# Second layer of a two-layer cross-attention block: weighted values in banks 3 and 4, with the second half's scores between them

## The edit

The weighted values of half k now go to bank 3 or 4, and each half waits for its own two quarters of the transposed probabilities. The scores of the second half of sequence s + 1 are issued between the two halves' weighted values. They wait for the eviction of all the transposed probabilities, no longer for that of the weighted values. Waits for the former users of banks 3 and 4 are added. ScalarE evicts both halves of the attention in a row, runs the exponentials of both halves in a row, then copies the second half of the values, and applies the relu last, in every step.

```diff
+AV_BANKS = (3, 4)
...
 def scores1(f, k):
-                elif k == 0:
-                    pe.wait_ge(e["pt_out"], 4 * (f - 1) + 2)
                 else:
-                    pe.wait_ge(e["at_out"], 2 * f)
+                    pe.wait_ge(e["pt_out"], 4 * (f - 1) + 2 + 2 * k)
...
 def weigh_values1(m, p, k):
                 pe.wait_ge(e["v_out"], 2 * (m + 1))
-                pe.wait_ge(e["pt_out"], 4 * m + 3 + k)
+                pe.wait_ge(e["pt_out"], 4 * m + 2 + 2 * k)
+                if k == 0:
+                    at_least(pe, e["ht_out"], m - 1)
+                    pe.wait_ge(a["x1t_out"], B)
+                else:
+                    at_least(pe, e["y_ready"], m)
+                pieces_out()
...
-                        mm = nc.tensor.matmul(ps[half(u), 6 + k, i * S:(i + 1) * S], ...
+                        mm = nc.tensor.matmul(ps[half(u), AV_BANKS[k], i * S:(i + 1) * S], ...
...
 def up1(m):
+                pe.wait_ge(e["at_out"], 2 * (upto_last(m + 2) - 1) + 1)
...
 TensorE, step1(s):
                     weigh_values1(s, p, 0)
+                if active(s + 1):
+                    scores1(s + 1, 1)
+                if active(s):
+                    weigh_values1(s, p, 1)
+                if tiles:
+                    pe.wait_ge(e["at_out"], 2 * (s + 1))
                 for n in tiles[2:3]:
                     positions(n, s + LAG, (4, 3))
-                if active(s):
-                    weigh_values1(s, p, 1)
...
                     values(s + 1, 0)
-                for n in tiles[4:5]:
-                    positions(n, s + LAG, (4, 3))
-                if active(s + 1):
-                    scores1(s + 1, 1)
-                for n in tiles[5:6]:
+                for n in tiles[4:6]:
                     positions(n, s + LAG, (4, 3))
...
 ScalarE, step1(s):
                 if active(s):
-                    evict_attn(s, e, (0,))
+                    evict_attn(s, e, (0, 1))
                 for n in tiles[2:3]:
                     evict_positions(n, (4, 3))
-                if active(s):
-                    evict_attn(s, e, (1,))
...
-                if active(s + 1) and tiles:
+                if active(s + 1):
                     exps(s + 1, 1, e)
-                if active(s - 1) and not tiles:
-                    relu(s - 1)
-                if active(s + 1):
                     evict_values(s + 1, 1 - p, 1)
-                if active(s + 1) and not tiles:
-                    exps(s + 1, 1, e)
                 for n in tiles[7:8]:
                     evict_positions(n, (4, 3))
-                if active(s - 1) and tiles:
+                if active(s - 1):
                     relu(s - 1)
```

More of the change, by code:

```diff
@@ L564, in weigh_values1 @@
                 pe.wait_ge(e["v_out"], 2 * (m + 1))
-                pe.wait_ge(e["pt_out"], 4 * m + 3 + k)
+                pe.wait_ge(e["pt_out"], 4 * m + 2 + 2 * k)
[5 more added lines that the diff above has]
+                pieces_out()
                 for i in range(4):
                     for u in range(2):
-                        mm = nc.tensor.matmul(ps[half(u), 6 + k, i * S:(i + 1) * S], VA1[p][:, 2 * (4 * k + i) + u, :],
+                        mm = nc.tensor.matmul(ps[half(u), AV_BANKS[k], i * S:(i + 1) * S], VA1[p][:, 2 * (4 * k + i) + u, :],
                                               PT[:, 2 * (4 * k + i) + u, :], start=True, stop=True)
@@ L781, in evict_attn @@
                     act.wait_ge(s["pv_ready"], 2 * m + k + 1)
-                    nc.scalar.copy(AT[:, 4 * k:4 * k + 4, :], ps[:, (k if s is a else 6 + k), :].rearrange("c (n q) -> c n q", n=4)).then_inc(s["at_out"], 1)
+                    nc.scalar.copy(AT[:, 4 * k:4 * k + 4, :], ps[:, (k if s is a else AV_BANKS[k]), :].rearrange("c (n q) -> c n q", n=4)).then_inc(s["at_out"], 1)
             def evict_k(f):
```

## The computation

```python
q, k, v, r = x @ Wq, ctx @ Wk, ctx @ Wv, pos @ Wr          # 16 heads of 64
ac = einsum('bqnd,bcnd->bnqc', q + content_bias, k)
bd = rel_shift(einsum('bqnd,brnd->bnqr', q + position_bias, r))
ef = where(segment, e1, e0)                                # of q + segment_bias
probs = softmax((ac + bd + ef) / 8 - 1e30 * mask)
attn = einsum('bnqc,bcnd->bqnd', probs, v)
ffn_in = layernorm(attn @ Wo + x)
out = layernorm(relu(ffn_in @ W1 + b1) @ W2 + b2 + ffn_in)
```

## The kernel as it stood

| what | us |
|---|---|
| time, median of 3 runs | 349.18 (348.61 to 349.95) |
| time of the profiled execution | 349.07 |
| span in the profile, slowest core | 347.2 (cores 344.3 to 347.2) |
| busy PE (TensorE matmul) | 295.6 (85%) |
| busy DVE (VectorE) | 242.0 (70%) |
| busy ACT (ScalarE) | 213.4 (61%) |
| busy POOL (GpSimd) | 131.0 (38%) |

### One profiled run, no edit

The page is one execution under the profiler, slowest core; times in us unless marked ns, Lnnn a source line. Parts: engine busy times, 40 slices in busy tenths (PEclk is TensorE's granted clock), DMA queues, the critical chain, the costliest instruction groups (busy, mean ns, idle before and its releaser), DMA issues.

```text
span 347.2 us, 6056 instructions; the slowest of 8 cores (344.3 to 347.2 us)
## 1 busy us (share of the span) xinstructions
PE 295.6 (85%) x2048; PEld 256.9 (74%) x2048; DVE 242.0 (70%) x440; ACT 213.4 (61%) x594; POOL 131.0 (38%) x115
## 2 busy tenths in 40 slices
PE   0886988989898989859788997999998989898873
PEld 0675766858596969559685997888898879797863
DVE  3797397686888888876614878573765784868654
ACT  3488797887858585921624135654778577674841
POOL 0627044271818182830006306051242644445031
PEclk9987698999999999969899898999999999999998
DMA  7996010101026100000635300222450303000000
GB/s 160 279 309 153 0 32 2 32 0 32 3 84 166 46 1 9 0 8 28 268 133 185 100 3 0 102 102 116 192 202 2 107 3 110 0 9 9 3 8 25
DMA packets 14934, 26.23 MB, mean 76 GB/s; under 512 B 5507, under 2 KB 10680, under 8 KB 14776
## 3 DMA queue, kind: packets, MB, share of 16 engines
q1 hardware_dynamic: 14904, 25.84, 23.3%
HBM read 16.54 MB, written 9.29 MB: 74 GB/s over the span
## 4 chain that ended last, share of the span: by engine, by line
PE 57%; DVE 18%; ACT 14%; issue 7%; DMA 1%; SPq 1%; POOL 1%; DVEq 0%; POOLq 0%; ACTq 0%
PE ps L545 9%; ACT P L821 8%; PE ps L513 6%; PE ps L422 5%; PE ps L465 5%; PE ps L568 4%; PE ps L496 4%; PE ps L433 4%; DVE RS L1071 3%; PE ps L355 3%; DVE P L1075 2%; PE ps L476 2%; PE ps L85 2%; DVE QB L1083 2%; DVE T L1095 2%
## 5 line engine op out<-in xcount | busy, mean ns | idle before, releaser
L821 ACT ACTIVATE P<-P,MX 128x77 f32<-128x77 f32 x256 | 67.5, 355 | 0.7 <-DVE MX L1201 0.7
L433 PE MATMUL ps<-ident,P 128*77 128x128 f32 x256 | 35.9, 286 | 15.4 <-DVE P L1075 15.2
L773 ACT COPY PT<-ps 77x512 f32<-77x512 f32 x64 | 34.0, 587 | 18.4 <-PE ps L433 18.4
L433 PEld LDWEIGHTS ps<-ident,P 128*77 128x77 f32 x256 | 29.3, 152 | 19.4 <-DVE P L1075 18.8
L1438 POOL TENSOR_TENSOR T<-segf,DS 128x1232 f32<-128x1232 f32 x8 | 18.1, 2266 | 60.8 <-DVE QT L1211 60.8
L1071 DVE TENSOR_REDUCE RS<-P 128x8 f32<-128x616 f32 x32 | 25.3, 791 | 20.1 <-ACT P L821 20.0
L1075 DVE TENSOR_TENSOR P<-P,RS 128x616 f32<-128x616 f32 x32 | 30.7, 958 | 1.1
L782 ACT COPY AT<-ps 128x512 f32<-128x512 f32 x32 | 18.7, 588 | 19.5 <-PE ps L568 13.2
L1197 DVE TENSOR_TENSOR P<-ps,T 128x616 f32<-128x616 f32 x16 | 12.7, 796 | 23.8 <-PE ps L545 23.8
L1448 POOL TENSOR_TENSOR rs<-ve,halfneg 128x1 f32<-128x1 f32 x16 | 13.9, 881 | 33.4 <-DVE ve L1237 33.4
L1379 POOL TENSOR_TENSOR T<-QE,rope_q 128x1024 f32<-128x1024 f32 x7 | 19.2, 2742 | 11.2 <-ACT QE L830 11.2
(11 more groups left out here) (157 smaller groups left out, 758.1 us busy)
## 6 DMA issues: line engine op xcount, KB each, us to landing
bd_scratch<-ev SPq DMA_DIRECT2D x32, 216.0 KB, 2.6
BD<-bd_scratch SPq DMA_DIRECT2D x8, 848.5 KB, 5.7
w_scratch<-BD SPq DMA_DIRECT2D x1, 1648.0 KB, 7.3
wo<-in_wo_dram SPq DMA_DIRECT2D x2, 512.0 KB, 7.5
WM<-w_scratch SPq DMA_DIRECT2D x1, 616.0 KB, 5.6
P<-in_wq_dram SPq DMA_DIRECT2D x2, 256.0 KB, 4.8
XT<-in_xT_dram SPq DMA_DIRECT2D x8, 64.0 KB
XC<-in_x_dram SPq DMA_DIRECT2D x8, 64.0 KB
```

Of the source, the lines that this page charges most:

```text
L433: mm = nc.tensor.transpose(ps[0:C, S_BANKS[n], (slot % 4) * S:(slot % 4 + 1) * S], P[:, slot, :], ident[:, :])
L773: nc.scalar.copy(PT[:, 4 * n:4 * n + 4, :], ps[0:C, S_BANKS[n], :].rearrange("c (n q) -> c n q", n=4)).then_inc(s["pt_out"], 1)
L821: last = nc.scalar.activation(P[:, n, :], P[:, n, :], ACT.Exp, bias=MX[:, n:n + 1])
```

## On the chip

Change in run time: +5.1%.

The changed kernel takes 366.83 us (median of 4 runs, 365.52 to 370.62) against 348.89 us before: a ratio of 1.0506, 95% interval 1.0462 to 1.0551. It is 17.9 us slower, three times the loss that was forecast and outside the range. The run of 370.62 us is a slow execution, in which the cores of one die show a lower granted clock, and the ratio leaves it out.

What follows compares the result with a forecast made beforehand. One dependent loop, from the second half's transposed probabilities to the next sequence's, was taken to bound the second layer. Losses 2.6 + 2.6 + 2.0 minus 0.9 gave 6.3, rounded down to 5.8: 355.0 us, range 351.5 to 358.0.

Steps and rivals of the forecast that it cites:

- step 1: Second layer's step with six position pieces in banks 4 and 3: gaps between pieces no longer filled, estimated 2 us lost.
- step 0: Second layer's step 0: forecast to win perhaps 0.5 us.
- the loop of the plain steps: Probabilities-to-next-probabilities loop, 14.66 us before: forecast 15.2, about 0.5 us a step lost in steps 2 to 6, 2.6 in all.
- the step down to 5.8: End of the forecast's sum: the terms' total loss of 6.3 us is rounded down to 5.8.
- The scores ahead of the value matmuls: In the loop, 1.95 us of second-half scores before the value copy's matmuls move the exponentials' start from 6.41 to 8.36.
- Two exponential blocks in a row: ScalarE in the loop: two 2.11 us blocks end at 12.58, against about 12.66 before; the later start spends the gain.
- The relu and the down projection: Loop's end: relu (1.14) behind the exponentials, then down projection (0.9 on the path) before the transposes, make it 15.2.
- the two key steps: Steps 2 and 4: first weighted values in bank 3 wait about 1.3 us for the key eviction, 2.6 for both.
- The last step: Last step: wins about 0.4 us, as the first half's weighted values need not wait for the third quarter.

## Looking back

### Why the prediction was wrong

The forecast was slower, by 5.8 us with a range of 2.3 to 8.8; measured were 17.9. The direction and its reason held, three terms did not: step 1, step 0 and the loop of the plain steps (3, 5 and 6, which have no pieces in the shared banks). The terms added up to 6.3, and the step down to 5.8 was given no reason. On the profiled core steps 2 to 6 lost 9.2 us where 5.2 was forecast (the longer loop and the waits of the key steps), step 1 lost 6.3 for 2, and step 0 lost 2.8 where 0.5 was to be won.

- The main cause of the outcome: the second half's scores, moved ahead of the value matmuls, put off the exponentials in every step, and the weighted values, moved into banks that the pieces use, wait for evictions and no longer cover them. Where banks 3, 4 and 5 also carry other pieces (steps 0, 1, 2 and 4) this costs most: with those steps put back alone the kernel took 353.07 us instead of 366.83, so they hold 13.8 of the 17.9 us. A second cut, across the first, shows the share of the order on TensorE: with only the scores of steps 2 to 6 back behind the value matmuls it took 359.42 us, 7.4 less.
- The scores ahead of the value matmuls put off the exponentials from 6.41 to 8.36 us into the loop of a step: right in kind, 8.64 in the trace. With the scores put back behind, the exponentials began at 6.40 and the loop of step 3 fell from 15.99 to 14.46 us.
- Two exponential blocks in a row gain nothing on balance: right. They ended 12.7 us into the loop, 12.58 forecast and 12.65 before. The two parts of this balance are real: with the scores put back the exponentials ended at 11.50.
- The relu and the down projection, behind the exponentials, make a plain loop 15.2: the mechanism was right, but it did not come last. The forecast gave VectorE's normalising multiply its old time. VectorE computes the segment terms between the two halves' normalisations; with the exponentials in a row, GpSimd's 2.27 us product, which these terms release, falls on the second half's multiply, and this takes 2.03 us instead of 0.86. The loop became 15.99. With the product moved ahead, the multiply took 0.80 and the loop was 15.22 us, the forecast number. So this step was mis-sized, 1.33 a step instead of 0.5, because the slowed multiply was put at nothing. That edit did not shorten the whole kernel beyond the noise (366.42 against 366.83 us).
- In the two key steps the weighted values wait 1.3 us for the key eviction: right, 1.40 in the trace. With the scores issued during that wait, these steps fell from 19.5 to 17.7 us.
- Step 1, with six position pieces in banks 4 and 3, costs 2 us: the term most wrong, 6.3 on the profiled core and 3.7 on five others. The forecast named the gaps between the pieces, which the weighted values and scores no longer fill, but did not add up the waits for the evictions of banks 3 and 4: they are 0.96, 0.69, 0.67 and 0.79 us. On three cores something was added that the forecast did not think of at all: TensorE fell to half clock (1.2 GHz) for some 6 us, worth 2.6 us (29.7 against 27.1 us on the cores without it in that step). The other five had such a stretch in step 2 or 4, worth 0.9 to 1.8 us, and no core had one in these steps in the kernel before.
- Step 0 gains perhaps 0.5 us: wrong in sign, it lost 2.8. An early position piece there uses bank 5, which the second value copy must have emptied; the copy went behind the exponentials, and the piece waited 1.70 us. With the copy back in front (and steps 1, 2 and 4 put back too) the piece ran at once and the step was 15.8 us on four cores and 16.6 on the others, against 15.5 before and 18.3 after on the profiled core.
- The last step wins about 0.4, since the first half's weighted values need not wait for the third quarter: 0.47 with all up to the end. The size is right; the reason was not tested by a run.

What stays open: steps 0, 1, 2 and 4 were put back together, so the shares of step 0 and step 1 in the kernel's time are read from step lengths and not from runs of their own; and how much of step 1 is due to the banks and how much to the scores having left their place between the pieces was not separated. That the idle times made the clock fall is argued and not shown: on core 3 the clock stayed up after the same idle time in step 1 that came ahead of its fall on core 5. And no run joins the scores in their old place with steps 0, 1, 2 and 4 put back, where the plain steps' 0.2 to 0.3 us would show whether the rest of the change gains anything.

### What to carry to other kernels

A block of work is free only while it covers a wait; before moving it earlier between two dependent blocks, walk its engine's order to the next result that another engine waits for, here the value copy, and add the block to that path. When a buffer or bank gets a second user, look up each step in which the first user is another one, and put the eviction time of that step into the sum. And a reordering on one engine shifts which operations of the other engines meet: list the large GpSimd products and see what VectorE does beside them in the new order.

### What the runs showed of the hardware

VectorE's multiply with two SBUF inputs (128x616, fp32) takes 0.80 us alone. Beside a GpSimd product that reads SBUF it ends 0.65 us after GpSimd's recorded end, whenever it starts. In the changed kernel it starts 0.89 us into the product and takes 2.03 (293.85 to 295.88, the product 292.96 to 295.23). With the scores put back behind the value matmuls it starts 1.10 in and takes 1.81. In the kernel before, it starts 2.07 in and takes 0.86. With VectorE's segment terms computed ahead of both normalisations, one multiply starts 0.07 us into another, 2.58 us long product and takes 3.17. In these runs the ends lie 0.64 to 0.67 us behind GpSimd's on all eight cores. VectorE's sum over a row beside the same product, which has one SBUF input, still took 0.79 us (0.80 alone). The Trainium skill (SBUF — State Buffer, "Who interferes with whom") says that a VectorE instruction with two SBUF inputs contends with a GpSimd instruction that reads SBUF, calls the shared ports an exclusive lock, and says that issue order decides who blocks. The traces agree but for 0.15 us: a multiply that waits for the end would end 0.80 behind it, and the recorded spans of GpSimd are rough.

The granted clock fell in the middle of the kernel although TensorE was never idle for long: on core 5 of the changed kernel the longest gap in the 4 us ahead of the stretch was 0.96 us. On cores 0, 2, 3 and 7 it fell in step 4, behind the 1.40 us wait for the keys. A single gap of 0.96 us is not enough, since the kernel before has longer ones in its plain steps and stays at 2.4 GHz, as its timeline (core 4) shows:

```profile
269.45 1.10 PE L433 MATMUL ps<-ident,P 128*77 128x128 f32 x8 [1.29 <-DVE P L1075]
```

With the down projection moved behind the transposes, which left gaps of 2.18 us ahead of them, there were three to six such stretches on each of cores 4 to 7. In the windows of core 5 of that kernel (window; its length, PE busy, PEld, DVE, ACT, POOL, granted clock, DMA share, GB/s):

```profile
260.00:276.00 16.00, 12.72 (x97) 10.86 (x96) 7.21 (x12) 10.84 (x34) 4.52 (x2) 1.00 0.15 55
276.00:280.00 4.00, 2.96 (x14) 2.97 (x15) 3.96 (x12) 1.41 (x3) 2.22 (x3) 0.62 0.02 4
```

With steps 0, 1, 2 and 4 put back no core had such a stretch between 220 and 340 us; with the down projection behind the transposes, which leaves the longest gaps, there were the most. So waiting went with a loss beyond its own length, 0.9 to 2.6 us a core in the changed kernel, though no run shows which gap sets it off.
